# A fused embedding, S4 and mixture-of-experts kernel: masks ahead of variances, statistics between rows, selection on logits, one-hots partly scaled on ScalarE

### Which function is being tuned?

```python
h = tok(x, W, b, cls_token, pos_embed)                      # patch projection, class row, positions
h = concatenate([h, txt(x_txt, emb0, emb1, emb2, proj1, proj2)], axis=1)
h = h + s4(layernorm(h))                                    # convolution along the 64, then silu
h = h + ffn(layernorm(h))

def ffn(x):                                                 # x: (7296, 256)
    gate = softmax(flat_x @ w_gate.T, axis=-1)              # 8 experts
    topk_scores, topk_idx = top_k(gate, 2)
    cw = (one_hot(topk_idx, 8) * topk_scores[..., None]).sum(axis=1)
    h = gelu(einsum('td,edh->teh', flat_x, W1) + b1, approximate=False)
    y = einsum('teh,ehd->ted', h, W2) + b2
    return einsum('ted,te->td', y, cw)
```

### What was edited?

On GpSimd, the masks of a later triple are issued ahead of the inverse deviation of the current one. The second norm's statistics start with 12 tiles, and each of the following row triples is followed by those of five more tiles. Selection compares logits, not exponentials, so it does not wait for ScalarE; the ranking uses one scan over all experts, restarted by a zero in `keep`, in an expert-major order; positions of both choices are taken together. Of every second batch of one-hots the scaling by row number runs on ScalarE, between the conversions of the first weights. TensorE's first expert product waits for `rank_ready` and two of the four first low halves. TensorE's loop body holds four slot tiles, not two. The diff, with the list of semaphore names left out:

```diff
@@ -211,6 +211,9 @@
         assert XT + 4 * GE <= OH and 3 * GE <= 2048
         g_log, g_ex, sel1, sel2 = [A[:, XT + GE * n:XT + GE * (n + 1)] for n in range(4)]
         selS, g_t, posf = [A[:, 7 * WEXP + GE * n:7 * WEXP + GE * (n + 1)] for n in range(3)]
+        sel12 = A[:, XT + 2 * GE:XT + 4 * GE]
+        keep = A[:, 6 * 2048:6 * 2048 + GE]
+        posw = A[:, 6 * 2048 + GE:6 * 2048 + 3 * GE]
 
         cnt, incl = g_ex, g_log
         gat = [0]
@@ -220,11 +223,13 @@
             assert gat[0] <= CHUNK
             return B[:, gat[0] - n:gat[0]]
 
-        zero57, mx, sm, pfa, pfb = [gs(TILES) for _ in range(5)]
+        mx, sm = [gs(TILES) for _ in range(2)]
+        pf = gs(2 * TILES).rearrange("p (j w) -> p j w", w=2)
         lo2, hi2, id2 = [gs(TILES).bitcast(F16).rearrange("p (j w) -> p j w", w=2) for _ in range(3)]
-        tot, pd, off = [gs(E) for _ in range(3)]
+        pd, off = [gs(E) for _ in range(2)]
+        tot = g_log.rearrange("p (e j) -> p e j", e=E)[:, :, TILES - 1]
         pdi, pdj = [gs(E).bitcast(I32) for _ in range(2)]
-        pint, lint = [gs(TILES).bitcast(I32) for _ in range(2)]
+        pint, lint = [gs(2 * TILES).bitcast(I32) for _ in range(2)]
         vz = gs(P)
         key, rank, end, ordf = [gs(E) for _ in range(4)]
         m64, n64 = [gs(E * E).rearrange("p (a b) -> p a b", b=E) for _ in range(2)]
...
@@ -306,6 +311,7 @@
 
         BOUNDS = [0, 9, 27, 57]
         GROUPS = 3
+        AHEAD, PER = 12, 5
         TRIPLES = TT // 3
 
         def toeplitz_share(k):
@@ -410,9 +416,9 @@
             for q in range(PT // 3):
                 inv_std(q)
             for k in range(TRIPLES):
-                inv_std(PT // 3 + k)
                 if k + 4 < TRIPLES:
                     masked(k + 4)
+                inv_std(PT // 3 + k)
 
 
             def gather(k):
@@ -555,12 +561,12 @@
 
             rows3 = rows[0:TOKENS, 0:D].rearrange("(j p) d -> p j d", p=P)
             std_group(0)
-            std_group(1)
             rows_high(0)
             rows_high(1)
             for k in range(TRIPLES2):
-                if k == 3:
-                    std_group(2)
+                for g in range(1, GROUPS):
+                    if 3 * (k + 2) == BOUNDS[g]:
+                        std_group(g)
                 if k + 2 < TRIPLES2:
                     rows_high(k + 2)
                 gate_copy(k)
@@ -585,8 +591,18 @@
             act.wait_ge(S["rows_dumped"], 16 * GROUPS)
             act.wait_ge(S["cw_dumped"], 16)
             act.wait_ge(S["lo_split"], 1)
-            for n in range(FIRST):
-                weights_high(n)
+
+            def scale_hots(b):
+                act.wait_ge(S["hot_step"], b + 1)
+                for u in range(BATCH):
+                    hot = hot_hi[b % HOTS][:, :, 2 * u:2 * u + 2]
+                    last = nc.scalar.activation(hot, hot, ACT.Copy, scale=rowid1[:, BATCH * b + u:BATCH * b + u + 1])
+                last.then_inc(S["hots_scaled"], 1)
+
+            for b in range(1, BATCHES, 2):
+                scale_hots(b)
+                if b // 2 < FIRST:
+                    weights_high(b // 2)
 
             def late_high(i, par):
                 act.wait_ge(late_loaded[par], 16 * i + 16)
@@ -821,21 +837,25 @@
             dve.wait_ge(S["h1_ready"], 32)
 
 
-            def group_stats(g):
-                for k in range(BOUNDS[g], BOUNDS[g + 1]):
-                    v.bn_stats(stats_all[:, 12 * k + 6:12 * k + 12], H3[:, k, EARLY:D]).then_inc(S["ln2_step"], 1)
-                    if k > BOUNDS[g]:
-                        group_aggr(k - 1)
-                group_aggr(BOUNDS[g + 1] - 1, True)
-
-            def group_aggr(k, last=False):
-
-                dve.wait_ge(S["ln2_step"], 2 * k + 1)
-                ins = v.bn_aggr(mv2[:, 2 * k:2 * k + 2], stats_all[:, 12 * k:12 * k + 12])
-                ins.then_inc(S["ln2_step"], 1)
-                if last:
-                    dve.wait_ge(S["ln2_step"], 2 * k + 2)
-                    dve.sem_inc(S["var2_ready"], 1)
+            def tile_stats(k):
+                v.bn_stats(stats_all[:, 12 * k + 6:12 * k + 12], H3[:, k, EARLY:D]).then_inc(S["ln2_step"], 1)
+
+            def tile_aggr(k):
+
+                dve.wait_ge(S["ln2_step"], k + 1)
+                v.bn_aggr(mv2[:, 2 * k:2 * k + 2], stats_all[:, 12 * k:12 * k + 12]).then_inc(S["aggr_step"], 1)
+
+            def some_stats(a, b):
+                for k in range(a, b):
+                    tile_stats(k)
+                    if k > a:
+                        tile_aggr(k - 1)
+                if b > a:
+                    tile_aggr(b - 1)
+                for g in range(GROUPS):
+                    if b > a and b == BOUNDS[g + 1]:
+                        dve.wait_ge(S["aggr_step"], b)
+                        dve.sem_inc(S["var2_ready"], 1)
 
             def group_rows(g):
                 dve.wait_ge(S["std2_ready"], g + 1)
@@ -854,6 +874,7 @@
                         last = v.tensor_scalar(x64[k % 3][:, D * s:D * (s + 1)], H3[:, j, :], mv2[:, 2 * j:2 * j + 1],
                                                std2[:, j:j + 1], ALU.subtract, ALU.mult)
                     last.then_inc(S["x64_ready"], 1)
+                    some_stats(min(AHEAD + PER * k, TILES), min(AHEAD + PER * (k + 1), TILES))
                     if k:
                         rows_low(k - 1)
 
@@ -863,12 +884,10 @@
                                 X16[:, 3 * k:3 * k + 3, 0, :], ALU.subtract).then_inc(S["row_ready"], 1)
 
             dve.wait_ge(S["early_stats"], TILES)
-            group_stats(0)
-            group_stats(1)
-            group_rows(0)
-            group_stats(2)
-            group_rows(1)
-            group_rows(2)
+            some_stats(0, BOUNDS[1])
+            some_stats(BOUNDS[1], AHEAD)
+            for g in range(GROUPS):
+                group_rows(g)
             rows_low(TRIPLES2 - 1)
 
 
@@ -888,36 +907,33 @@
             dve.wait_ge(S["row_ready"], TRIPLES2)
             dve.wait_ge(S["gate_done"], TILES // 3)
             logits = bank(7, GE)
-            g.add(v.memset(zero57, 0.0))
+            g.add(v.memset(keep, 1.0))
             g(v.tensor_reduce(mx, j3(logits), AX.X, ALU.max))
+            g.add(v.memset(keep.rearrange("p (e j) -> p e j", e=E)[:, :, 0], 0.0))
             v.tensor_tensor(j3(g_log), j3(logits), per_tile(mx), ALU.subtract).then_inc(S["exp_in"], 1)
-            dve.wait_ge(S["exp_out"], 1)
-            def first_max(scores, sel):
-                g(v.tensor_reduce(mx, j3(scores), AX.X, ALU.max))
+
+
+            def first_of(scores, sel):
                 g(v.tensor_tensor(j3(g_t), j3(scores), per_tile(mx), ALU.is_equal))
                 g(v.tensor_tensor(j3(g_t), j3(g_t), per_expert(rev_sb[:, :]), ALU.mult))
                 g(v.tensor_reduce(mx, j3(g_t), AX.X, ALU.max))
                 g(v.tensor_tensor(j3(sel), j3(g_t), per_tile(mx), ALU.is_equal))
 
-            first_max(g_ex, sel1)
-            g(v.scalar_tensor_tensor(out=g_log, in0=sel1, scalar=-2.0, in1=g_ex, op0=ALU.mult, op1=ALU.add))
-            first_max(g_log, sel2)
+            first_of(logits, sel1)
+            g(v.scalar_tensor_tensor(out=posf, in0=sel1, scalar=-1e30, in1=logits, op0=ALU.mult, op1=ALU.add))
+            g(v.tensor_reduce(mx, j3(posf), AX.X, ALU.max))
+            first_of(posf, sel2)
             g(v.tensor_tensor(selS, sel1, sel2, ALU.add))
             dve.sem_inc(S["sel_ready"], 1)
+            dve.wait_ge(S["exp_out"], 1)
             g(v.tensor_reduce(sm, j3(g_ex), AX.X, ALU.add))
             g(v.reciprocal(sm, sm))
             g(v.tensor_tensor(j3(g_ex), j3(g_ex), per_tile(sm), ALU.mult))
-
             g(v.tensor_tensor(posf, g_ex, selS, ALU.mult))
             dve.sem_inc(S["cw_ready"], 1)
 
             dve.wait_ge(S["ranks_done"], 1)
-            g(v.tensor_copy(cnt, bank(1, GE)))
-            for e in range(E):
-                g.add(v.tensor_tensor_scan(j3(incl)[:, :, e], j3(cnt)[:, :, e], zero57, 0.0, ALU.add, ALU.add))
-            g.sync()
-            g(v.tensor_copy(tot, j3(incl)[:, TILES - 1, :]))
-            g(v.tensor_tensor(incl, incl, cnt, ALU.subtract))
+            g(v.tensor_tensor_scan(incl, keep, bank(1, GE), 0.0, ALU.mult, ALU.add))
             g(v.tensor_scalar(pdi, tot, float(SUB * P - 1), None, ALU.add))
             g(v.tensor_scalar(pdj, pdi, 8, 8, ALU.arith_shift_right, ALU.logical_shift_left))
             g.add(v.tensor_copy(pd, pdj))
@@ -940,19 +956,16 @@
             g(v.tensor_copy(ord_i, ordf))
             dve.sem_inc(S["order_ready"], 1)
             dve.wait_ge(S["ranks_done"], 2)
-            g(v.tensor_tensor(cnt, bank(0, GE), incl, ALU.add))
+            g(v.tensor_tensor(j3(cnt), j3(bank(0, GE)), incl.rearrange("p (e j) -> p j e", e=E), ALU.add))
             g(v.tensor_tensor(j3(cnt), j3(cnt), per_expert(off), ALU.add))
-            g.add(v.tensor_tensor(g_t, cnt, sel1, ALU.mult))
-            g(v.tensor_tensor(g_log, cnt, sel2, ALU.mult))
```

(80 more changed lines are left out.)

### What did one profiled run look like?

One profiled execution on the slowest core, in us unless ns is written; L12 is line 12 of the kernel. 1 busy time (PEld: TensorE's weight loads), 2 busy tenths in 40 slices (PEclk: granted clock), 3 DMA queues, 4 the chain that ended last, 5 costly groups with the idle time before them and its releaser, 6 DMA issues.

```text
span 1027.5 us, 27459 instructions
## 1 busy us (share of the span) xinstructions
PE 903.7 (88%) x8485; PEld 779.5 (76%) x8486; DVE 673.3 (66%) x1720; ACT 378.4 (37%) x728; POOL 463.3 (45%) x404
## 2 busy tenths in 40 slices
PE   6996778936536799999999999999999999999994
PEld 4764448926423688888888888888888888888884
DVE  8996553699799666666757676555556464655552
ACT  1113566637710343443434343323333232323330
POOL 6765331000001156565655556554645555555543
PEclk9998998966655799999999999999999999999997
DMA  8960000065570546555555654444444444444432
GB/s 232 208 117 1 1 1 2 3 209 197 166 188 11 95 105 137 121 132 122 131 124 122 129 120 92 78 78 78 69 83 70 82 70 79 72 74 81 72 62 31
DMA packets 128338, 98.75 MB, mean 96 GB/s; under 512 B 84154, under 2 KB 116289, under 8 KB 128161
## 3 DMA queue, kind: packets, MB, share of 16 engines
q0 software_dynamic: 26448, 39.21, 22.9%
q1 hardware_dynamic: 78140, 43.30, 16.9%
q10 hardware_dynamic: 23704, 15.65, 5.3%
HBM read 48.86 MB, written 32.49 MB: 79 GB/s over the span
## 4 chain that ended last, share of the span: by engine, by line
PE 71%; DVE 18%; POOL 4%; issue 4%; ACT 2%; DMA 1%; DVEq 0%; POOLq 0%; SPq 0%; ACTq 0%
PE PS L1254 11%; PE PS L1255 11%; PE PS L1256 11%; PE PS L1271 11%; PE PS L1269 11%; PE PS L1270 11%; PE PS L1185 3%; POOL std_all L389 1%; PE PS L1131 1%; DVE stats_all L820 1%; ACT arena L553 1%; DVE arena L977 1%; DVE arena L791 1%; DVE arena L974 1%; POOL ring_arena L403 1%
## 5 line engine op out<-in xcount | busy, mean ns | idle before, releaser
L604 ACT ACTIVATE arena<-PS,b_sb 128x256 f32<-128x256 f32 x512 | 214.5, 470 | 418.0 <-PE PS L1256 409.9
L441 POOL DMA_INDIRECT out_rows<-arena,sid x128 | 239.6, 1872 | 270.6 <-DVE arena L1069 238.8
L1254 PE MATMUL PS<-arena 128*128 128x256 f16 x1024 | 279.9, 273 | 14.2 <-issue 14.2
L1255 PE MATMUL PS<-arena 128*128 128x256 f16 x1024 | 279.9, 273 | 0.0
L1256 PE MATMUL PS<-arena 128*128 128x256 f16 x1024 | 279.9, 273 | 0.0
L1269 PE MATMUL PS<-arena 128*128 x1024 | 279.1, 273 | 0.0
L1271 PE MATMUL PS<-arena 128*128 x1024 | 279.1, 273 | 0.0
L1270 PE MATMUL PS<-arena 128*128 x1024 | 279.1, 273 | 0.0
L427 POOL DMA_INDIRECT arena<-rows,sid x128 | 137.0, 1070 | 216.9 <-DVEq L1002 172.4
L1061 DVE SCALAR_TENSOR_TENSOR arena<-PS,arena 128x512 f32<-128x512 f32 x64 | 44.3, 692 | 228.2 <-issue 214.2
L1048 DVE TENSOR_TENSOR arena<-arena 128x512 f16<-128x512 f32 x256 | 177.3, 692 | 8.8
(11 more groups left out here) (221 smaller groups left out, 919.5 us busy)
## 6 DMA issues: line engine op xcount, KB each, us to landing
ring_arena<-in_wts SPq DMA_DIRECT2D x28, 512.0 KB, 3.7
out_rows<-arena ACTq DMA_DIRECT2D x1, 7296.0 KB, 23.3
arena<-in_xP SPq DMA_DIRECT2D x18, 384.0 KB, 10.0
rows<-arena ACTq DMA_DIRECT2D x1, 3840.0 KB, 13.3
rows<-arena ACTq DMA_DIRECT2D x1, 2304.0 KB, 8.7
arena<-in_wts SPq DMA_DIRECT2D x4, 512.0 KB, 5.6
arena<-rows,sid POOLq DMA_INDIRECT x128, 2.8
arena<-arena SPq DMA_TRANSPOSE x128
```

What stands on the lines that cost most here:

```text
L441: pool.indirect_dma_start(out, bass.IndirectOffsetOnAxis(ap=sid[:, c:c + 1], axis=0), ys[k % 2][:, D * u:D * (u + 1)], None, compute_op=AL ...
L604: nc.scalar.activation(hg[q][:, 256 * c:256 * (c + 1)], bank(2 + q, 256, 256 * c), ACT.Gelu, bias=b1_sb[:, bass.ds(e * FCH + (2 * q + c), 1)],
L1254: t.matmul(dst, hi, xhi[s][:, 256 * c:256 * (c + 1)], start=c == 0, stop=False)
L1255: t.matmul(dst, hi, xlo[s][:, 256 * c:256 * (c + 1)], start=False, stop=False)
```

### How long did it take before?

| | us |
|---|---|
| kernel before, median of 3 runs (1028.56 to 1029.63) | 1029.29 |
| the profiled execution's own time | 1029.28 |
| span of the profiled execution | 1027.5 |
| TensorE matmul busy in it | 903.7 |
| VectorE busy | 673.3 |
| GpSimd busy | 463.3 |
| ScalarE busy | 378.4 |

### Did it help?

New time over old: 0.9736, so faster.

The kernel after took 1002.22 us (median of 4 runs, 1000.99 to 1002.93) against 1029.38 us before (1028.56 to 1029.63): 27.2 us less, a ratio of 0.9736 with a 95% interval of 0.9719 to 0.9753.

What follows compares the result with a forecast made beforehand. TensorE was taken to set the pace without a gap from about 341 us, so the experts' earlier start counts. Text 12.6, second norm 0, routing 4.5, one-hots 4, expert start 3: 24 us less, 1005 us; range 998 to 1014.

Steps and rivals of the forecast that it cites:

- text term: Text stage: with masks first, the loop closes over two triples; a triple falls from 6.3 to 4.9 us, nine save 12.6 us.
- Second norm: Second norm stage: mixing rows and statistics starts ScalarE earlier, but this is given back: 0 us, perhaps 2 us lost.
- The step that failed: Second norm: the claim that the earlier start is given back, leaving 0 us gained.
- Its second part: Second norm: after the nine triples mixed with statistics, ten triples go at ScalarE's 2.06 us.
- Its first part: Second norm: VectorE feeds ScalarE late, nine triples with five tiles of statistics each at 3.3 us.
- Routing: Routing stage: shorter waits, one scan and fewer small operations, with a larger memset, together save 4.5 us.
- The wait for the exponential and one maximum: Routing: both leave the path, 0.6 + 0.64 us.
- The ranks: Routing: eight scans, their copy and the subtraction (1.46 + 0.64 + 0.64 us) become one scan, put at 0.8 us.
- The positions: Routing: five small operations go; no separate size given within the 4.5 us.
- One-hots: One-hot stage: nine of nineteen batches lose one VectorE operation, 4.2 us, if ScalarE's work fits; counted as 4 us.
- Start of the experts: Start of expert stage: TensorE no longer waits for the table and two of four weight remainders; 3 us saved.
- The loop body of four tiles: Expert stage: TensorE already runs without a gap, 1835 matmuls in 200 us, so the longer body brings nothing.

### Why was the prediction right, and where it was off?

The forecast was 1005 us, 24 us less than before, in a range of 998 to 1014 us; the kernel took 1002.2 us, 27.2 us less. The way it argued holds: TensorE sets the pace without a gap from the first expert product on (1835 matmuls in 200 us before and after), so each microsecond by which that product starts earlier is kept, apart from the clock at its start. The product started 27.6 us earlier, at 313.64 rather than 341.25 us.

**Main cause: the masks ahead of the inverse deviation, in the text stage.** With that exchange alone the kernel took 1014.5 us rather than 1029.0, 14.4 us of the 27.2. GpSimd runs its program in order. Before, the masks that a later triple needs stood behind the inverse deviation of the current one, which waits for VectorE's statistics, which wait for TensorE's projection, which waits behind the transposes of those masks: a loop closed in every triple, 6.3 us long. With the masks ahead it closes over two triples, and TensorE's own 4.58 us a triple (0.48 transposes, 1.30 projection, 2.80 Toeplitz) set the pace, busy in 42.00 of 42 us. Doing the masking twice, 1.05 us more a triple on GpSimd, shows it: in the old order the kernel took 14.7 us longer, with a triple at 7.2 to 9.0 us, in the new order the triple stayed at 4.58 us and the kernel took about 2 us longer.

**The text term was mis-sized: 12.6 us forecast, 15.3 measured.** It counted nine triples falling from 6.3 to an assumed 4.9 us. The matmuls of a triple take 4.58 us, and between the nine transposes lie eight steps, not nine: 51.68 us before (93.17 to 144.85), 38.18 after (91.14 to 129.32), 13.5 us less. And one gain was left out: the first of the later masks no longer stand behind a seventh inverse deviation, which starts the sequence 1.7 us earlier (92.14 us before, 90.03 after, of which 0.42 us came from unchanged code ahead). Part of the 15.3 comes and goes with the clock: with the exchange alone the stage was 14.45 us shorter, its first step lasting 7.0 us rather than 6.1, with the first Toeplitz matmuls partly at the low clock (3.55 us rather than 2.80).

**Second norm: 0 us forecast, perhaps 2 lost; 1.1 gained.** The step that failed is that the whole earlier start would be given back. Its second part came true: the last ten triples went at ScalarE's 2.06 us each, 20.6 us in all. Its first part was mis-sized: nine triples with five tiles of statistics each were put at 3.3 us, 29.7 us, and took 28.7. With the 4.0 us ahead of the first rows its own terms make 54.3 us for the stage, as much as the 54.4 before. The first step was 2.2 us, most of the others 3.06 (212.47 to 215.53), and two were 4.0 and 4.1, where VectorE waited for ScalarE's deviations of the next group. That 1 us is the gain: the stage took 53.3 us rather than 54.4, and 53.3 also with this part of the change alone, which brought the kernel from 1029.4 to 1028.0 us.

**Routing: 4.5 us forecast, 3.5 measured.** This part was not run alone; its terms are read from the same operations in the two traces. The wait for the exponential and one maximum brought 1.4 us, less 0.3 for the larger memset. The ranks (eight scans, copies and a subtraction made one scan) brought 1.9: from the first of them to the padded totals 3.01 us before, 1.14 after. The positions, forecast as five small operations less, brought only 0.5 (6.40 to 5.86 us), because the first addition, which now reads the ranks in expert-major order, takes 0.96 us where it took 0.63, and because one multiplication and one sum over 912 elements (1.11 and 1.10 us) are hardly shorter than two of each over 456, whose starts had lain 0.55 us apart. The one scan took 1.10 us for 456 elements, not the 0.8 put for it, where other operations on 456 elements take 0.63. The Trainium skill, "DVE: opcode table, instruction layouts, handler registers and perf-mode slots", section "6. Datapath and trigger behaviour", says that this scan runs at half throughput. The trace points the same way: 1.10 us against 0.63, 1.7 times as long.

**One-hots: 4 us forecast, 4.2 measured.** VectorE paces that stage. A pair of batches went from six operations to five, 2.35 us, and ScalarE's three scalings and one weight conversion (1.35 + 1.04 us, partly overlapped) fit in it with nothing to spare. Nine operations of 0.47 us are 4.2 us, so nothing was taken back; the prediction had rounded down for TensorE. With all scaling back on VectorE the stage went from 22.5 to 26.7 us and the kernel to 1006.8 us.

**Start of the experts: 3 us forecast, 3.1 measured.** As forecast, the turned rows come last now: the first product waits for their DMA and not for VectorE. With the old waits put back TensorE's idle time ahead of the first product was 13.95 us rather than 10.46 and the kernel took 1006.3 us. The loop body of four tiles was forecast to bring nothing, and brought nothing (1835 matmuls in 200 us before and after, 1834 with the old waits).

**What the prediction lacked: 1.2 us lost to the clock.** The windows before, then after, around the first expert matmuls (the clock is the third number from the end, 0.50 is 1.2 GHz and 1.00 is 2.4 GHz):

```profile
341.25:344.50 3.25, 3.25 (x16) 2.31 (x17) 0.00 (x0) 0.39 (x1) 2.64 (x3) 0.50 0.25 64
344.50:350.00 5.50, 5.50 (x52) 4.89 (x50) 3.59 (x8) 4.85 (x10) 1.14 (x2) 0.99 0.30 81
```

```profile
313.64:319.40 5.76, 5.76 (x28) 4.11 (x29) 3.63 (x12) 2.44 (x4) 1.89 (x2) 0.50 0.21 49
319.40:325.00 5.60, 5.60 (x52) 5.01 (x51) 4.88 (x8) 4.23 (x10) 2.03 (x2) 0.99 0.49 116
```

TensorE ran at 1.2 GHz for 3.3 us before and for 5.8 after, 16 and 28 matmuls. Each takes 0.213 us there rather than 0.109, so twelve more cost 1.2 us: 27.6 - 1.2 is the 26.4 us by which the spans differ. Each kernel has one trace, so whether the change or chance made the low clock last longer stays open; other variants had 2.5 to 5.5 us. The Trainium skill, "TensorE: Matmul & The Clock Gate", section "Wait — 56ns, not 53.3ns?", gives the step from matmul to matmul as columns over 1.2 GHz when cold, and columns over 2.4 GHz plus about 2.5 ns when warm. For 256 columns that makes an estimate of 0.213 and 0.109 us, and the trace agrees: 0.213 and 0.109.

**The sum.** That 24 us came as near as it did to 27.2 (26.4 by the spans) is in part luck: 2.7 and 1.1 us too little for the text stage and the second norm stand against 1.0 too much for the routing and 1.2 for the clock.

### What carries over to other kernels?

In a pipeline of engines that each run in order, ask for every wait in the repeated part what stands behind it in the queue, and over how many iterations each loop of dependences closes; work that feeds a later iteration goes ahead of work that waits for the current one. If the next limit is an engine that is busy throughout, the new pace is the sum of its own operations in one iteration, read from the trace, not an assumed one. An operation moved to an idle engine is worth its step from start to start on the engine that it leaves, as long as the other engine's work for the same period still fits.

### What did the runs show of the hardware that was not expected?

Delay in a loop can cost more than itself. With the masking done twice in the old order a triple took 7.39 us at a granted clock of 0.94, and the next 9.01 at 0.81, after TensorE had been idle for 2.75 us; the kernel lost 14.7 us where nine delays of 1.05 us make 9.5. Over the eight steps between the transposes 4.5 us more than the delays were lost, and that is exactly what the transposes and projections lasted longer (0.90 for 0.55 us, up to 2.6 for 1.31). Why the clock fell in some steps and not in others was not tried. In the kernel before, with 6.34 us a triple, the clock was 1.00 from 100 to 150 us.

How long the low clock lasts at the start of the expert products differs from trace to trace though the same matmuls are issued: 3.3 us before, 5.8 after, 2.5 with the old waits put back in the kernel after (318.04 to 320.57), about 5 with the masks ahead alone. With one trace a kernel it is open whether the kernel or the execution decides. One execution was also 3.4 us ahead of the kernel before in stages whose code was the same. One-microsecond differences between variants of this kernel are therefore no finding by themselves, and stages are better compared from event to event.
